# The first phase rewritten: one matmul pass for distances and logits, token-major influence, an inverse list for the expert order

### What is the reference?

```python
xn = layernorm(x)                                   # x: (8, 512, 256), 32 tiles of 128 tokens
# splats, S = 64
d2 = maximum(sum(xn*xn, -1) + sum(pos*pos, -1) - 2 * (xn @ pos.T), 0)
infl = exp(-0.5 * d2 / scales**2) * abs(importance)             # (8, 512, 64)
total = maximum(sum(infl, axis=1), 1e-8)
gathered = einsum('bns,bnd->bsd', infl, xn) / total
enc = relu(gathered @ We + be)
trans = einsum('bsd,sde->bse', enc, Wt) + bt
dec = trans @ Wd + bd
flow = einsum('bns,bsd->bnd', infl, dec)                        # in the second phase
# experts, E = 8, cap = 512
probs = softmax(xn @ Wr);  eidx = argmax(probs)
rank = position of the token among those of its expert, in order of tokens
keep = rank < cap
dispatch[eidx, rank] = token                                    # (8, 512), 0 where empty
xe = xn[dispatch];  ye = relu(xe @ W1) @ W2 * p * valid         # in the second phase
```

### What does the change do?

Distances and logits come from one matmul per tile and half of the features: `xnT` tiles are the weights and a table `RW` of 64 columns of -2 times the splats and 8 columns of `Wr` is streamed. The squared length of a token comes from its variance. The influence has the tokens on the partitions, and its sum comes with the gather from a column of ones behind `xn`. The loop is unrolled, and in step i PE turns batch i, multiplies batch i-1 and gathers batch i-2. The normalization moves to ACT, the influence to POOL. The scatter and the zeroing of `scratch_xe` are gone: `scratch_xe` holds the tokens in their own order, an inverse list `rows_of` is made by 32 bf16 matmuls of indicator tiles, and the second phase loads each expert's tokens by four indirect transfers. Among the loads of the phase, the weights `We`, `Wd`, `be`, `btT` and `bdb` now come behind all of `x`.

```diff
+                load(0)
+                load(1)
+                sp.dma_start(splat[:, :], T["splat"]).then_inc(w_in, 16)
+                sp.dma_start(srow[:, 0, :], row_of(T["sscale"], P)).then_inc(w_in, 16)
+                sp.dma_start(srow[:, 1, :], row_of(T["simp"], P)).then_inc(w_in, 16)
+                sp.dma_start(RW[:, :, S:SE], T["Wr"].rearrange("(c p) e -> p c e", p=P)).then_inc(w_in, 16)
+                for b in range(2, B):
+                    load(b)
+                sp.dma_start(We[:, :, :], T["We"].rearrange("(c p) e -> p c e", p=P)).then_inc(w_in, 16)
...
+                for b in range(B):
+                    part = slice(b * (S // B), (b + 1) * (S // B))
+                    sp.dma_start(Wt[:, part, :], T["Wt"].rearrange("s d e -> d s e")[:, part, :]).then_inc(wt_in, 16)
+                    sp.wait_ge(xn_ready, b + 1)
+                    sp.dma_start(T["xe"][b * N:(b + 1) * N, :].rearrange("(j p) d -> p j d", p=P), xn[:, tiles(b), 0:D]).then_inc(stored, 16)
+                    sp.wait_ge(xnT_ready, b + 1)
+                    sp.dma_start(T["xnT"][b], xnT[:, b % RING, :, :]).then_inc(xnT_out[b % RING], 16)
+                    if b:
+                        sp.wait_ge(it_copied, b)
+                        sp.dma_start(T["inflT"][b - 1], inflT[:, b - 1, :]).then_inc(stored, 16)
...
-                for t in range(NT):
-                    nc.gpsimd.indirect_dma_start(
-                        out=T["xe"], out_offset=bass.IndirectOffsetOnAxis(ap=slot0[:, t:t + 1], axis=0),
-                        in_=xn_all[:, t, :], in_offset=None, bounds_check=B * N - 1, oob_is_err=False,
-                    ).then_inc(scattered0, 16)
-                pool.wait_ge(scattered0, 16 * NT)
...
+                        Q.tensor_tensor(infl[:, tiles(b), :], ex[:, b % 2, :, :], mid_dim(srow[:, 6, :], J), ALU.mult).then_inc(infl_ready, 1)
...
             @block.tensor
...
+                pe.wait_ge(consts, 3)
+                pe.wait_ge(w_in, 16 * NW)
...
-                    for c in range(C):
-                        nc.tensor.matmul(d2p[0:S, :], ones[:, 0:S], sqT[:, c, :], start=(c == 0), stop=False)
-                        mm = nc.tensor.matmul(d2p[0:S, :], splT[:, c, :], xnTc[:, c, :], start=False, stop=(c == C - 1))
-                    mm.then_inc(d2_done, 1)
...
+                for i in range(B + 2):
+                    if i < B:
+                        pe.wait_ge(xn_ready, i + 1)
+                        if i >= 2:
+                            pe.wait_ge(xnT_ready, i - 1)
+                        for j in range(J):
+                            for c in range(C):
+                                mm = turn(tp[:, i % 2, c, j * P:(j + 1) * P], xn[:, i * J + j, c * P:(c + 1) * P], ident[:, :])
+                        mm.then_inc(tp_done, 1)
+                    if 1 <= i <= B:
+                        b = i - 1
+                        pe.wait_ge(xnT_ready, b + 1)
+                        if b >= 2:
+                            pe.wait_ge(cb_taken, b - 1)
+                        for j in range(J):
+                            for c in range(C):
+                                mm = M(both(b)[:, j, :], xnT[:, b % RING, c, j * P:(j + 1) * P], RW[:, c, :], start=(c == 0), stop=(c == C - 1))
+                        mm.then_inc(cb_done, 1)
+                    if i >= 2:
+                        b = i - 2
+                        pe.wait_ge(infl_ready, b + 1)
+                        if b:
+                            pe.wait_ge(it_copied, b)
+                        for j in range(J):
+                            mm = turn(itp[0:S, j * P:(j + 1) * P], infl[:, b * J + j, :], ident[:, :])
+                        mm.then_inc(it_done, 1)
+                        pe.wait_ge(gath_taken if b else tables_ready, b if b else 1)
+                        for j in range(J):
+                            mm = M(gap[0:S, 0:D + 1], infl[:, b * J + j, :], xn[:, b * J + j, :], start=(j == 0), stop=(j == J - 1))
+                        mm.then_inc(gath_done, 1)
...
+                for n in range(CH):
+                    pe.wait_ge(row_ready, n + 1)
+                    pe.wait_ge(low_ready, n + 1)
+                    pe.wait_ge(high_ready, n + 1)
+                    for i in range(GR):
+                        mm = M(cb[:, 0, 0:2 * NT], in_row[:, n, i, :], ids[:, n, i, :, :].rearrange("p k t -> p (k t)"),
+                               start=(n + i == 0), stop=(n + i == CH + GR - 2))
+                mm.then_inc(ids_done, 1)
                 pe.wait_ge(tr_ready, 1)
-                for b in range(B):
-                    if b:
-                        pe.wait_ge(dec_copied, b)
-                    nc.tensor.matmul(dcp[0:S, 0:D], trT[:, :, b], Wd[:, :], start=True, stop=True).then_inc(dec_done, 1)
+                for k in range(B // 2):
+                    if k >= 2:
+                        pe.wait_ge(dec_copied, k - 1)
+                    for h in range(2):
+                        mm = M((itp, gap)[k % 2][0:S, h * D:(h + 1) * D], trT[:, :, 2 * k + h], Wd[:, :], start=True, stop=True)
+                    mm.then_inc(dec_done, 1)
...
             @block.vector
...
                 V.tensor_tensor(oh[:, :, :], ra[:, :, :], last_dim(r1[:, :], E), ALU.is_equal).then_inc(oh_ready, 1)
+                ve.wait_ge(enc_done, 1)
+                V.tensor_scalar(encT[:, :, :].rearrange("p s b -> p b s"), cb[:, 0, 0:B * S].rearrange("p (b s) -> p b s", s=S),
+                                be[:, 0:1], 0.0, ALU.add, ALU.max).then_inc(enc_ready, 1)
                 ve.wait_ge(oh_ready, 1)
                 ve.wait_ge(rank_done, 1)
...
                 def load_expert(e):
                     if e:
                         wait_filled(pool, place["x", e - 2, 1])
-                    nc.gpsimd.dma_start(xe[:, :, :], T["xe"][e * N:(e + 1) * N, :].rearrange("(j p) d -> p j d", p=P)).then_inc(xe_in, 16)
+                    for j in range(J):
+                        nc.gpsimd.indirect_dma_start(
+                            out=xe[:, j, :], out_offset=None, in_=T["xe"],
+                            in_offset=bass.IndirectOffsetOnAxis(ap=G["rows_of"][:, e * J + j:e * J + j + 1], axis=0),
+                            bounds_check=B * N - 1, oob_is_err=False).then_inc(xe_in, 16)
```

More of the change, by code:

```diff
@@ L15 @@
 P = 128
-ZROW = 2304
 class Steps:
@@ L211, in phase_norm_route0 @@
         bdb = sb("bdb", [S, D])
[L212 to L219, removed]
-        lg = sb("lg", [P, NT, E])
[L221 to L225, removed]
+        xn = sb("xn", [P, NT, D + 1])
+        xnT = sb("xnT", [P, RING, C, N])
+        stats = sb("stats", [P, 2, J, 6])
+        mv = sb("mv", [P, NT, 2])
+        rstd, shift, xx, xx1 = (sb(n, [P, NT]) for n in ("rstd", "shift", "xx", "xx1"))
+        lg = sb("lg", [P, NT, E])
+        d2 = sb("d2", [P, 2, J, S])
+        ex = sb("ex", [P, 2, J, S])
+        infl = sb("infl", [P, NT, S])
+        inflT = sb("inflT", [S, B, N])
+        tot = sb("tot", [S, B, 2])
         gathered = sb("gathered0", [S, B, D])
-        inN = sb("inN", [P, J, S])
         gT = sb("gT", [P, C, B, S])
@@ L260, in phase_norm_route0 @@
[L260 to L263, removed]
+        dec = sb("dec", [S, B, D])
+        ra, rb, oh = (sb(n, [P, NT, E]) for n in ("ra", "rb", "oh"))
+        r1, r2, ptok = (sb(n, [P, NT]) for n in ("r1", "r2", "ptok"))
@@ new lines, in phase_norm_route0, with both @@
+        idp = sb("idp0", [P, NT])
+        tp = psum("tp", [P, 2, C, N])
+        cb = psum("cb", [P, 2, 512])
+        itp = psum("itp", [P, 512])
+        gap = psum("gap", [P, 512])
+        def both(b):
+            return cb[:, b % 2, 0:J * SE].rearrange("p (j s) -> p j s", s=SE)
+        xnT_out = [sem("xnT_out%d" % k) for k in range(RING)]
+        x_in = [sem("x_in%d" % b) for b in range(B)]
+        w_in, wt_in, consts, rows_const = sem("w_in"), sem("wt_in"), sem("consts"), sem("rows_const")
@@ new lines, in phase_norm_route0 @@
+        g_turned, gT_ready, enc_done, enc_ready, tr_done, tr_ready, dec_done, dec_copied = (
+            sem(n) for n in ("g_turned", "gT_ready", "enc_done", "enc_ready", "tr_done", "tr_ready", "dec_done", "dec_copied"))
+        r_sub, r_exp, oh_ready, rank_done, slots_ready = (sem(n) for n in ("r_sub", "r_exp", "oh_ready", "rank_done", "slots_ready"))
+        eq_ready, row_ready, low_ready, high_ready, ids_done = (sem(n) for n in ("eq_ready", "row_ready", "low_ready", "high_ready", "ids_done"))
@@ L268, in _, with load @@
             def _(sp):
[L269 to L284, removed]
+                def load(b):
+                    sp.dma_start(x_all[:, tiles(b), :], T["x"][b].rearrange("(j p) d -> p j d", p=P)).then_inc(x_in[b], 16)
+                load(0)
[7 more added lines that the diff above has]
+                sp.dma_start(We[:, :, :], T["We"].rearrange("(c p) e -> p c e", p=P)).then_inc(w_in, 16)
+                sp.dma_start(Wd[:, :], T["Wd"]).then_inc(w_in, 16)
```

(200 more changed lines are left out.)

226 lines of the change are left out of this document (81 added, 145 removed).

### What does the profiler show before the change?

One profiled execution on the slowest core, in us unless ns is written; L12 is line 12 of the kernel. 1 busy time (PEld: TensorE's weight loads), 2 busy tenths in 40 slices (PEclk: granted clock), 3 DMA queues, 4 the chain that ended last, 5 costly groups with the idle time before them and its releaser, 6 DMA issues. The chain is left out here.

```text
span 2277.5 us, 28246 instructions
## 1 busy us (share of the span) xinstructions
PE 2036.5 (89%) x8892; PEld 1132.0 (50%) x8892; DVE 1304.8 (57%) x3974; ACT 773.0 (34%) x1383; POOL 399.7 (18%) x373
## 2 busy tenths in 40 slices
PE   5767789999999999987479999998699999999997
PEld 3445434444444445435445556665245556556556
DVE  3331465656656465566578888773545545555453
ACT  2210154454444445452123333332213323332322
POOL 1015000000000000053133221111213212312221
PEclk8765899999999999996579999999799999999998
DMA  5224423242322333134521111111200100101010
GB/s 174 94 88 164 124 77 99 85 125 62 104 84 92 106 84 111 29 98 167 204 74 42 47 42 47 47 47 40 83 5 19 34 32 29 33 24 38 19 38 28
DMA packets 106458, 167.40 MB, mean 74 GB/s; under 512 B 21225, under 2 KB 65359, under 8 KB 106200
## 3 DMA queue, kind: packets, MB, share of 16 engines
q1 hardware_dynamic: 87048, 114.56, 15.6%
q0 software_dynamic: 15056, 46.98, 6.7%
q10 hardware_dynamic: 4224, 4.19, 0.7%
HBM read 108.08 MB, written 57.16 MB: 73 GB/s over the span
## 5 line engine op out<-in xcount | busy, mean ns | idle before, releaser
L1019 DVE TENSOR_REDUCE nm<-MX 128x2 f32<-128x1024 f32 x256 | 312.7, 1222 | 280.0 <-PE MX L903 279.3
L819 ACT ACTIVATE PT<-EX 128x512 f32<-128x512 f32 x512 | 277.6, 597 | 93.2 <-PE EX L891 90.2
L1635 PE MATMUL gp<-gate,xT 128*128 x568 | 258.4, 598 | 0.6 <-ACT xT L1585 0.6
L2115 DVE TENSOR_TENSOR pm<-S,wd 128x512 f32<-128x512 f32 (+3 forms) x256 | 113.5, 485 | 156.6 <-PE S L1982 156.3
L1635 PEld LDWEIGHTS gp<-gate,xT 128*128 128x128 f32 x568 | 103.5, 192 | 104.4 <-issue 104.4
L916 PE MATMUL AV<-PT,V 128*32 128x512 f32 x1024 | 137.6, 609 | 0.8 <-ACT OT L854 0.6
L891 PEld LDWEIGHTS EX<-Qs,Ks 50*128 50x128 f32 x512 | 48.3, 185 | 180.9 <-issue 89.7
L891 PE MATMUL EX<-Qs,Ks 50*128 50x512 f32 x512 | 129.5, 503 | 8.8 <-ACT PT L819 4.6
L1643 PE MATMUL yp<-lin,hidT 128*128 x568 | 134.5, 380 | 0.8 <-ACT hidT L1602 0.8
L903 PE MATMUL MX<-Ks,Qs 48*128 48x512 f32 x512 | 116.8, 451 | 18.0 <-DVE nm L1019 17.5
L951 PE MATMUL WB<-xeT,W 128*128 128x512 f32 x256 | 126.6, 627 | 5.1 <-DVEq L1042 4.3
(11 more groups left out here) (359 smaller groups left out, 3404.4 us busy)
## 6 DMA issues: line engine op xcount, KB each, us to landing
W<-in_W POOLq DMA_DIRECT2D x16, 1024.0 KB, 7.2
scratch_parts<-parts SPq DMA_DIRECT2D x32, 512.0 KB, 3.8
Qs<-scratch_parts SPq DMA_DIRECT2D x192, 64.0 KB, 2.2
Ks<-scratch_parts SPq DMA_DIRECT2D x192, 64.0 KB, 2.2
scratch_ys<-ysb SPq DMA_DIRECT2D x71, 128.0 KB, 1.7
gate<-in_gate SPq DMA_DIRECT2D x16, 512.0 KB, 11.9
x_all<-in_x SPq DMA_DIRECT2D x8, 512.0 KB, 5.8
scratch_xnT<-xnTc SPq DMA_DIRECT2D x8, 512.0 KB, 5.5
```

What stands on the lines that cost most here:

```text
L819: A(PT[:, t % 2, 2 * p + e, :], EX[:, (4 * t + 2 * p + e) % 3, :], ACT.Exp).then_inc(e_done, 1)
L1019: v.tensor_reduce(nm[:, g % 2, :, s], MX[:, :, :], AX.X, ALU.max, negate=True).then_inc(max_taken, 1)
L1635: mm = M(gp[:, g, :], xT[:, c, :], gate[:, c, ds(e, 1), g * HID:(g + 1) * HID].squeeze(1), start=(c == 0), stop=(c == C - 1))
L2115: V.tensor_tensor(pm[:, t % 2, e, 0:n], S[:, (2 * t + e) % 3, 0:n], weights(b, c), ALU.mult).then_inc(p_ready, 1)
```

### How long did it take before?

| stretch, us | PE busy | DVE busy | ACT busy | POOL busy | granted clock of PE |
|---|---|---|---|---|---|
| 0 to 40 | 20.78 | 13.64 | 8.30 | 5.47 | 0.96 |
| 40 to 100 | 45.68 | 22.01 | 15.45 | 4.00 | 0.70 |
| 100 to 150 | 38.11 | 17.73 | 10.16 | 2.01 | 0.70 |
| 150 to 200 | 37.17 | 12.89 | 0.00 | 28.51 | 0.53 |

### What happened to the run time?

The kernel now needs 3.8% less time.

The kernel after the change takes 2192.92 us (median of 4 runs, 2191.35 to 2195.03), beside 2278.59 us for the kernel before (2276.74 to 2283.45). The ratio is 0.9621, with a 95% interval of 0.9604 to 0.9639: faster by 3.8%, some 86 us. The forecast was 2232 us with a range of 2213 to 2250 us. The sign was right, and the gain is nearly twice the one foretold.

The account below looks back on a forecast made before the run. The prediction took the first phase's loop to be bound by a chain, not an engine. It summed 41 us (loop) + 9 (tail) - 3 (gathered loads) = 47 us saved, so 2232 us, between 2213 and 2250 us.

Parts of the forecast that it names:

- The old loop is bound by a chain of waits, not by an engine: First phase's loop over eight batches: a chain sets 15.3 us a batch, 107.2 us from first to eighth gathered result.
- A step of the new loop takes 9 us, 6 to 7 us if the clock rises: First phase's loop: PE's remaining work sets 9 us a step, nine steps to the last gather; loop ends 41 us earlier.
- Widening the product from 8 to 72 columns costs 1.5 us a batch: Logit matmuls on PE in the first phase's loop: widening from 8 to 72 columns adds 1.5 us a batch.
- Dropping the distance matmuls saves their time: PE in the first phase's loop: the change drops 36.8 us of distance matmuls, 4.6 us a batch.
- PE begins at 22 us, since the small loads stand behind all of x: Start of first phase: nine small loads now follow all eight loads of x; PE begins near 22 us, not 8.6 us.
- encT ahead of the ranks saves 9 us: First phase's tail: encT moves ahead of the rank chain, about 8 us behind the last gather, not 17.2; saves 9 us.
- The decode in pairs saves 4 us and the inverse list costs 4 us: First phase's tail: decode in pairs saves 4 us; the matmuls of the inverse list cost 4 us.
- The gathered loads cost 3 us of the second phase: Second phase on POOL: four gathered loads per expert replace the scatter, mostly in idle time; charged 3 us.

### Why was the prediction wrong?

The main cause of the measured gain: in the new loop PE never waits, so its own work at full clock sets the step, and a batch takes 5.08 us where it took 15.3 us. That is 74.0 us of the 92.8 us by which the first phase became shorter. Of the 74 us, 45 stay when the distance matmuls, which the change dropped, are put back into the new loop (8.78 us a batch); the other 29 are their removal. With the stages' lag alone undone, and the work the same, a batch took 11.37 us, the granted clock fell from 1.00 to 0.77, and the kernel took 0.9795 of the time before the change in place of 0.9621. With the normalization put on the chain as well, and the distance matmuls back, a batch took 20.6 us and the kernel 1.0091 of the time before the change.

- *The old loop is bound by a chain of waits, not by an engine.* Half right. PE's waits there came to some 25 us of the 107 us between the first and the eighth gathered result, 3.6 us of the 15.3 us a batch; the rest was PE's own work at a granted clock of 0.71. The forecast's own terms said as much: 13.5 us of work a batch. So the waits were real, but most of the 15.3 us was PE's work, slowed by the clock and with the distance matmuls in it. The run with all stages in one chain does not settle the old loop's share, as its order is stricter than the old one: PE waited 6.3 us a batch for normalized tokens in it, and 2.1 us at most in the old loop.
- *A step of the new loop takes 9 us, 6 to 7 us if the clock rises.* This step failed: it measured 5.08 us, and carries most of the miss. The waits were taken out of the sum, but the work was left at the price that it had in the loop with waits. That price holds the lower clock, 0.71 between 40 and 145 us. The rise of the clock was named and then left out of the sum; even 6 to 7 us was too much. The sum itself was off too: its terms (3.3 for the logits, 1.5 for their widening, 3.6 for the gather, some 2 for the transposes) add up to 10.4 us and not to 9. Two rows of the kernel before show what the clock does to the same 16 records:

```profile
30.79 1.95 PE L405 MATMUL lgp<-Wr,xnTc 128*128 128x8 f32 x16 [1.29 <-ACT xnTc L349]
...
45.08 3.58 PE L405 MATMUL lgp<-Wr,xnTc 128*128 128x8 f32 x16 [1.28 <-ACT xnTc L349]
```

  The full price was 1.95 us and stood in the trace; the forecast took 3.3 us, the mean, and for the gather 3.6 us where the new one measures 1.95 us. No gather of the kernel before was quicker than 2.86 us, so its full price was not to be read there; the new gather took 3.52 us where the lag was undone and the clock was low.
- *Widening the product from 8 to 72 columns costs 1.5 us a batch.* It cost nothing: 1.90 us for 72 columns at a clock of 1.00, 1.95 us for 8. The weight loads are the same 128 columns wide in both, and the 16 of a batch took 1.86 us in both. The Trainium skill says in "TensorE: Matmul & The Clock Gate", LDWEIGHTS, that a weight load's time goes by the columns of the weights; the two times of 1.86 us agree with it.
- *Dropping the distance matmuls saves their time.* With the lag, yes: put back, they cost 3.70 us a batch, 29.2 us in all. Without the lag they cost less than nothing: a batch took 10.16 us with them and 11.37 us without, because they filled a wait of 2.7 us and the clock stayed at 1.00. So the removal is worth its 29 us only together with the lag.
- *PE begins at 22 us, since the small loads stand behind all of x.* Right in kind, 3.6 us too late: it began at 18.42 us, and waited for the last of those loads. Only five of the nine stand behind all of x, but PE waits for all nine. The loop's end, forecast at 103 us, came at 70.8 us: some 4 us of the difference are this start, some 28 us the step.
- *encT ahead of the ranks saves 9 us.* Right, and a little more: 10.5 us. Put back behind the ranks, it made the tail 7.9 to 9.4 us longer, by the two traces of the kernel after.
- *The decode in pairs saves 4 us and the inverse list costs 4 us.* Mis-sized: together they were put at nothing, and from the end of the `Wt` matmuls to the second phase were 18.9 us and are 10.6 us. The 32 bf16 matmuls of the list took 1.87 us, and decode and copies 5.4 us in place of 13.0 us.
- *The gathered loads cost 3 us of the second phase.* Not seen: at the start of that phase's last indirect loads the kernel was still 92.65 us ahead of the old one, of 92.8 us. Behind that point 4.9 us were lost by the end, with a granted clock of 0.50 near the end of the second phase where the kernel before had 1.00. Of eight traces, five had that stretch at 0.50 and three at 1.00, two of the three with the gathered loads, so neither these loads nor the change as a whole is shown to be its cause.

The terms by measurement: 74.0 for the loop (forecast 41), 18.8 for the tail (forecast 9), less 4.9 for the later clock (forecast 3, for another reason), is 87.9 us, the difference of the profiled spans.

Not tried alone were the unrolled loop and the narrow against the wide product at equal order, and no run had the old order itself, so how much of the old 15.3 us a batch each of them held stays open.

### What carries over to other kernels?

When a change takes the waits out of a loop whose matmul engine ran at a reduced granted clock, price the work that is left by rows of the same trace at full clock, not by the means of the loop: the means hold the lower clock as well, here 3.3 us for what took 1.95 us. Do not count a removed matmul as a gain while the engine waits behind it; here four of them a batch were worth 3.7 us with the pipeline and minus 1.2 us without. In a loop across several engines the first question is which stage stands on the chain only because of its place in an engine's order; moving the stages a batch apart was worth more than the work that was removed (44 us against 29 us of the loop, each undone alone).

### What did the runs show of the hardware?

More work made a loop faster: four more matmuls of 512 columns a batch took the loop from 11.37 to 10.16 us a batch, with a granted clock of 1.00 (2.4 GHz) in place of 0.77, a mean between the two levels. In the slower loop the clock was low right behind a wait of 2.66 us: the gather took 3.52 us there and 1.95 us in the loop with more work. The Trainium skill says in "TensorE: Matmul & The Clock Gate", What's actually happening, that the throttled state is the default and activity releases it; the pair of runs agrees. A busy PE was not enough, though: the 64 `Wt` matmuls, with 8 moving columns each, kept it busy without a gap for 27.48 us, before and after the change, and the granted clock was 0.50 throughout.

A stretch far from a change can run at either level and shift the total: the same instructions near the end of the second phase took 62.5 us with a clock of 1.00 towards their end in three of eight traces and 67.8 to 68.3 us with 0.50 in five. Both traces of the kernel after were among the five, the one of the kernel before among the three. What decides it is open, so a difference of 5 us between two of these kernels should be looked for there first.
